# Own step tables for the last two blocks of a fused attention and Mamba-2 kernel, and two Newton chains on VectorE

## The edit

The constants become two kinds of tables, one for stage A and one for stage B. All blocks but the last two keep the old numbers. Block 31's stage A has a table of its own, and stage B one for block 30 and one for block 31. In the latter the scan of chunk c+1 (src) stands ahead of the output of chunk c (y). For block 31 both Newton iterations (layer norm and rms norm), three rounds each, are done by VectorE behind the guess it makes, in three operations a round, in place of GpSimd's four. All uses of a K_ constant become a_of(g) or b_of(g).

```diff
-K_X1T, K_UT, K_DT, K_DAT, K_CUM, K_YT, K_OUT = 3, 9, 15, 25, 27, 30, 0
-K_U = (6, 7)
-K_XBC = (11, 16, 20, 26)
-K_Z = (10, 11, 13, 15)
-K_XSB = (26, 27, 28, 29)
-K_SRC = (1, 5, 9, 13)
-K_CB = (2, 6, 10, 14)
-K_Y = (4, 8, 12, 17)
-K_SUM = (6, 10, 14, 19)
-K_SQ = (8, 12, 16, 21)
+STEPS_A = StepsA(ln=1, x1t=3, u=(6, 7), ut=9, z=(10, 11, 13, 15), xbc=(11, 16, 20, 26), dt=15, dt2=17, dat=25, cum=27,
+                 xsb=(26, 27, 28, 29))
+LAST_A = StepsA(ln=1, x1t=1, u=(4, 5), ut=6, z=(8, 8, 10, 10), xbc=(11, 12, 13, 14), dt=10, dt2=12, dat=18, cum=19,
+                xsb=(19, 20, 20, 21))
+STEPS_B = StepsB(src=(1, 5, 9, 13), cb=(2, 6, 10, 14), y=(4, 8, 12, 17), sum=(6, 10, 14, 19), sq=(8, 12, 16, 21),
+                 rms=22, yn=(27, 28), yt=30)
+NEXT_B = StepsB(src=(2, 6, 10, 14), cb=(3, 7, 11, 15), y=(5, 9, 13, 16), sum=(7, 11, 15, 18), sq=(8, 12, 16, 19),
+                rms=20, yn=(22, 22), yt=23)
+LAST_B = StepsB(src=(1, 3, 6, 9), cb=(2, 5, 8, 11), y=(4, 7, 10, 13), sum=(6, 9, 12, 14), sq=(7, 10, 13, 15),
+                rms=16, yn=(18, 18), yt=19)
...
-def xbc_at(g, m):
-
-    return K_XBC[m] if g < G - 1 else K_XBC[0] + m
+def a_of(g):
+
+    return STEPS_A if g < G - 1 else LAST_A
+
+
+def b_of(g):
+
+    return STEPS_B if g < G - 2 else NEXT_B if g == G - 2 else LAST_B
...
# GpSimd
-                if 0 <= s - 1 < G and K == K_LN + 2:
+                if 0 <= s - 1 < G - 1 and K == STEPS_A.ln + 2:
                     norm(s - 1)
...
-                    if K == K_RMS + 2:
+                    if K == b_of(g).rms + 2 and g < G - 1:
                         root_mean(g)
...
-                if 0 <= s - 1 < G and K_DT + 3 <= K < K_DT + 7:
-                    softplus(s - 1, K - K_DT - 3)
+                if 0 <= s - 1 < G and 1 <= K - a_of(s - 1).dt2 < 5:
+                    softplus(s - 1, K - a_of(s - 1).dt2 - 1)
...
# VectorE
+            def newton(w):
+
+                for _ in range(3):
+                    e.drain()
+                    v.tensor_tensor(w[:, 1, :], w[:, 3, :], w[:, 3, :], ALU.mult)
+                    e.drain()
+                    v.scalar_tensor_tensor(w[:, 1, :], w[:, 1, :], -0.5, w[:, 0, :], ALU.mult, ALU.mult)
+                    e.drain()
+                    ins = v.scalar_tensor_tensor(w[:, 3, :], w[:, 1, :], 1.5, w[:, 3, :], ALU.add, ALU.mult)
+                return ins
...
                     rsqrt_guess(nw, nwi, mv[:, :, 1], 1.0, 1e-5).then_inc(ln_guess, 1)
+                    if g == G - 1:
+                        newton(nw)
+                        e.drain()
+                        v.scalar_tensor_tensor(nw[:, 4, :], mv[:, :, 0], -1.0, nw[:, 3, :], ALU.mult, ALU.mult)\
+                            .then_inc(ln_ready, 1)
...
                         wait(e, xw_ready, n)
+                        if g == G - 1:
+                            e.drain()
                         v.tensor_tensor_scan(lt[:, :, :].rearrange("p h i -> p (h i)"),
...
                 rsqrt_guess(rw, rwi, ms[:, :], 0.25 / C, 1e-5).then_inc(rms_guess, 1)
+                if g == G - 1:
+                    newton(rw).then_inc(rms_ready, 1)
```

More of the change, by code:

```diff
@@ L1 @@
+from collections import namedtuple
 from contextlib import ExitStack
@@ L46 @@
 POOL_LOW = tuple(range(STEPS))
-K_X1T, K_UT, K_DT, K_DAT, K_CUM, K_YT, K_OUT = 3, 9, 15, 25, 27, 30, 0
-K_U = (6, 7)
-K_XBC = (11, 16, 20, 26)
-K_Z = (10, 11, 13, 15)
-K_XSB = (26, 27, 28, 29)
-K_SRC = (1, 5, 9, 13)
-K_CB = (2, 6, 10, 14)
-K_Y = (4, 8, 12, 17)
-K_SUM = (6, 10, 14, 19)
-K_SQ = (8, 12, 16, 21)
+StepsA = namedtuple("StepsA", "ln x1t u ut z xbc dt dt2 dat cum xsb")
+StepsB = namedtuple("StepsB", "src cb y sum sq rms yn yt")
+STEPS_A = StepsA(ln=1, x1t=3, u=(6, 7), ut=9, z=(10, 11, 13, 15), xbc=(11, 16, 20, 26), dt=15, dt2=17, dat=25, cum=27,
[8 more added lines that the diff above has]
+                rms=16, yn=(18, 18), yt=19)
+K_OUT = 0
 K_XT = (13, 19)
 K_XB = 4
-K_RMS = 22
-K_YN = (27, 28)
-K_LN = 1
 K_BN = 20
@@ L123, in fills_at @@
     A, Bk, O = s - 1, s - 2, s - 3
+    a, b = a_of(A), b_of(Bk)
     if K == K_OUT and 0 <= O < G:
@@ L126, in fills_at @@
     if 0 <= A < G:
-        if K == K_X1T:
+        if K == a.x1t:
             out += [("x1T", A, 0), ("x1T", A, 1)]
-        if K == K_UT:
+        if K == a.ut:
             out += [("uT", A, 0), ("uT", A, 1)]
-        if K == K_DAT:
+        if K == a.dat:
             out += [("dAT", A, 0)]
-        if K == K_CUM:
+        if K == a.cum:
             out += [("cumT", A, 0)]
         for t in range(QT):
-            if K == K_Z[t]:
+            if K == a.z[t]:
                 out += [("z", A, t)]
         for c in range(QT):
-            if K == K_XSB[c]:
+            if K == a.xsb[c]:
                 out += [("xsB", A, c)]
@@ L142, in fills_at @@
         for c in range(QT):
-            if K == K_CB[c]:
+            if K == b.cb[c]:
                 out += [("cb", Bk, c)]
-            if K == K_Y[c]:
+            if K == b.y[c]:
                 out += [("y", Bk, c)]
-        if K == K_YT:
+        if K == b.yt:
             out += [("yT", Bk, 0), ("yT", Bk, 1)]
@@ L157, in fills_at @@
     if (p := proj_at(s, K)) is not None:
-        b, j, part = p
-        out += [("qk", b * NB + j, 0)] if part == 0 else [("v", b * NB + j, part - 1)]
-    if (b := gate_at(s)) is not None:
+        batch, j, part = p
+        out += [("qk", batch * NB + j, 0)] if part == 0 else [("v", batch * NB + j, part - 1)]
+    if (batch := gate_at(s)) is not None:
         if K == 4:
-            out += [("se1", b, 0)]
+            out += [("se1", batch, 0)]
         if K == 7:
-            out += [("se2", b, 0)]
-    if 0 <= Bk < G and K in K_Y:
-        out += [("st", Bk, K_Y.index(K))]
+            out += [("se2", batch, 0)]
+    if 0 <= Bk < G and K in b.y:
+        out += [("st", Bk, b.y.index(K))]
     return out
@@ L654, in _ @@
                             load_q(h)
-                    if s == G and K == K_X1T + 2:
+                    if s == G and K == LAST_A.x1t + 2:
                         load_last()
@@ L659, in _ @@
                         e.dma_start(og_d[s - 3], og[:, :, :]).then_inc(og_stored, 16)
-                    if K == K_X1T + 1 and 0 <= s - 1 < G - 1:
+                    if K == STEPS_A.x1t + 1 and 0 <= s - 1 < G - 1:
                         e.wait_ge(x1c_done, 2 * (s - 1) + 2)
                         e.dma_start(x1_d[s - 1], x1c[:, :, :]).then_inc(x1_stored, 16)
-                    if K == K_CUM and 0 <= s - 1 < G:
+                    if 0 <= s - 1 < G and K == a_of(s - 1).cum:
                         decay_rows(s - 1)
@@ L829, in step @@
                 if 0 <= g < G:
-                    if K == K_RMS + 2:
+                    if K == b_of(g).rms + 2 and g < G - 1:
                         root_mean(g)
                     for c in range(QT):
-                        if K == K_SRC[c]:
+                        if K == b_of(g).src[c]:
                             sources(g, c)
-                        if K == K_CB[c]:
+                        if K == b_of(g).cb[c]:
                             decays(g, c)
-                        if K == K_SUM[c]:
+                        if K == b_of(g).sum[c]:
                             outputs(g, c)
-                if 0 <= s - 1 < G and K_DT + 3 <= K < K_DT + 7:
-                    softplus(s - 1, K - K_DT - 3)
+                if 0 <= s - 1 < G and 1 <= K - a_of(s - 1).dt2 < 5:
+                    softplus(s - 1, K - a_of(s - 1).dt2 - 1)
                 if s % NB == 1 and s // NB + 1 < B and K == 0:
@@ L906, in stage_a @@
             def stage_a(g, K):
-                if K == K_X1T:
+                if K == a_of(g).x1t:
                     if g == 0:
@@ L921, in stage_a @@
                 for r in range(2):
-                    if K == K_U[r]:
+                    if K == a_of(g).u[r]:
                         e.wait_ge(ln_ready, g + 1)
@@ L928, in stage_a @@
                         ins.then_inc(u_done, 1)
-                if K == K_UT:
+                if K == a_of(g).ut:
                     for h in range(CH):
@@ L935, in stage_a @@
                                      scale=gcol[:, h:h + 1]).then_inc(uT_done, 1)
-                if K == K_DT + 1:
+                if K == a_of(g).dt + 1:
                     e.wait_ge(dtabs_ready, g + 1)
                     e.activation(dtt[:, 2, :], dtt[:, 1, :], ACT.Exp, scale=-1.0).then_inc(dtexp_done, 1)
-                if K == K_DAT - 1:
+                if K == a_of(g).dat - 1:
                     e.wait_ge(dt_ready, g + 1)
@@ L944, in stage_a @@
                     cv = conv_bank(g, m)
-                    if K == xbc_at(g, m):
+                    if K == a_of(g).xbc[m]:
                         e.wait_ge(xbc_filled, g * CM + m + 1)
@@ L950, in stage_a @@
                                      scale=cw[:, m, HALO:TAPS]).then_inc(tap_done, 1)
-                    if K == xbc_at(g, m) + 3:
+                    if K == a_of(g).xbc[m] + 3:
                         n = g * CM + m
```

(34 more changed lines are left out.)

## What the kernel has to compute

```python
# layer 0
q, k, v = wq @ xf + bq, wk @ xf + bk, wv @ xf + bv      # q, k: 32 rows, v: 256
out = softmax(q.T @ k) applied to v;  x = gamma * out + x
# layer 1, u: tokens x 256
u = (u - mu) * rsqrt(var + 1e-5) * norm_g + norm_b
z, xBC, dt = split(u @ in_w.T)                          # 256, 512, 4
dt = softplus(dt + dt_bias)
xBC = silu(causal depthwise conv of 4 taps + conv_b)    # xs 256, B 128, C 128
state = state * exp(dt * A) + (dt * xs) B;  y = state C + Dp * xs
y = y * silu(z);  y = y * rsqrt(mean(y * y) + 1e-5) * rms_w
out = y @ out_w.T
attn = sigmoid(se2_w @ relu(se1_w @ mean(out) + se1_b) + se2_b)
return x + out * attn                                   # attn: one per image, channel
```

## The kernel as it stood

| | |
|---|---|
| time, median of 3 runs | 3107.33 us (3104.92 to 3109.52) |
| the profiled execution's own time | 3107.73 us |
| its span in the profile | 3105.6 us |
| TensorE busy | 2928.8 us, 94% |
| VectorE, ScalarE, GpSimd busy | 2068.1, 1926.2, 1994.4 us |

### One profiled run, no edit

The page is one execution under the profiler, slowest core; times in us unless marked ns, Lnnn a source line. Parts: engine busy times, 40 slices in busy tenths (PEclk is TensorE's granted clock), DMA queues, the critical chain, the costliest instruction groups (busy, mean ns, idle before and its releaser), DMA issues. The chain is left out here.

```text
span 3105.6 us, 62448 instructions
## 1 busy us (share of the span) xinstructions
PE 2928.8 (94%) x20696; PEld 2256.1 (73%) x20696; DVE 2068.1 (67%) x3577; ACT 1926.2 (62%) x3806; POOL 1994.4 (64%) x3087
## 2 busy tenths in 40 slices
PE   6889999999999999999999999999999999999974
PEld 3767777777767777777777777777777777777752
DVE  5556666766766676666776667676766667776653
ACT  2556666666656666666665666666666666666642
POOL 2446665677665676666676666676777667777753
PEclk9999999999999999999999999999999999999985
DMA  3111111111311112122221122112121111112021
GB/s 121 53 32 43 47 58 58 32 49 55 98 71 65 58 65 89 68 78 75 91 84 37 65 72 87 65 68 89 40 90 36 50 64 45 68 50 70 35 96 68
DMA packets 102512, 200.94 MB, mean 65 GB/s; under 512 B 18768, under 2 KB 41936, under 8 KB 97808
## 3 DMA queue, kind: packets, MB, share of 16 engines
q1 hardware_dynamic: 98192, 195.08, 18.5%
q10 hardware_dynamic: 4000, 1.86, 0.2%
HBM read 131.21 MB, written 64.75 MB: 63 GB/s over the span
## 5 line engine op out<-in xcount | busy, mean ns | idle before, releaser
L727 POOL TENSOR_TENSOR p_lo<-p,p_hi 128x512 f16<-128x512 f32 x1024 | 1220.0, 1199 | 737.0 <-ACT p_hi L890 587.7
L883 ACT ACTIVATE p<-p_et 128x512 f32<-128x512 f32 x1024 | 614.6, 600 | 574.6 <-PE p_et L1141 511.1
L1159 PE MATMUL acc<-v_hi,p_hi 128*128 128x257 f16 x4096 | 954.5, 273 | 6.6 <-DVE work L1463 5.6
L1161 PE MATMUL acc<-v_lo,p_hi 128*128 128x256 f16 x4096 | 952.4, 273 | 0.0
L1419 DVE TENSOR_REDUCE maxes<-p_mx 128x1 f32<-128x1024 f32 x508 | 619.3, 1219 | 267.9 <-PE p_mx L1120 267.6
L890 ACT ACTIVATE p_hi<-p 128x512 f16<-128x512 f32 x1024 | 646.2, 631 | 8.3
L1167 PE MATMUL acc<-v_hi,p_lo 128*128 128x257 f16 x4096 | 622.8, 274 | 17.1 <-POOL p_lo L727 17.1
L1159 PEld LDWEIGHTS acc<-v_hi,p_hi 128*128 128x128 f16 x4096 | 403.6, 99 | 133.2 <-issue 71.8
L1161 PEld LDWEIGHTS acc<-v_lo,p_hi 128*128 128x128 f16 x4096 | 400.6, 98 | 103.3 <-issue 43.4
L1167 PEld LDWEIGHTS acc<-v_hi,p_lo 128*128 128x128 f16 x4096 | 399.9, 98 | 70.4 <-POOL p_lo L727 18.3
L1141 PE MATMUL p_et<-qs,kst 98*128 98x256 f16 x2048 | 393.1, 273 | 3.6 <-ACT p L883 2.9
(11 more groups left out here) (214 smaller groups left out, 4139.9 us busy)
## 6 DMA issues: line engine op xcount, KB each, us to landing
work<-rows_d SPq DMA_DIRECT2D x32, 1024.0 KB, 4.9
xin<-in_x_dram SPq DMA_DIRECT2D x48, 512.0 KB, 5.0
xr<-in_x_dram SPq DMA_DIRECT2D x32, 512.0 KB, 3.7
x_d<-x1c SPq DMA_DIRECT2D x31, 512.0 KB, 3.1
og_d<-og SPq DMA_DIRECT2D x29, 512.0 KB, 2.7
mix_x<-x_d SPq DMA_DIRECT2D x25, 512.0 KB, 4.7
mix_o<-og_d SPq DMA_DIRECT2D x24, 512.0 KB, 5.6
out_dram<-mix_o SPq DMA_DIRECT2D x24, 512.0 KB, 3.0
```

The lines of the kernel that those rows point to most:

```text
L727: e.tensor_tensor(p_lo[:, n % RING, :], p32[:, n % P32S, :], p_hi[:, n % RING, :], ALU.subtract).then_inc(lo_pool, 1)
L883: e.activation(p32[:, n % P32S, :], p_et[:, :], ACT.Exp).then_inc(exp_done, 1)
L1159: e.matmul(acc[:, t, 0:C + 1], p_hi[:, r, at:at + P], v_hi[:, 2 * k + kk, 0:C + 1], start=(k == 0 and kk == 0), stop=False)
L1161: e.matmul(acc[:, t, 0:C], p_hi[:, r, at:at + P], v_lo[:, 2 * k + kk, :], start=False, stop=False, skip_group_check=True)
```

## Expected

Only the tail behind block 31's attention changes, where work waits in program order and VectorE limits the gain. Terms 12 + 3 + 2 = 17 us, from 3107.3 to about 3090 us, range 3083 to 3098.

## Timing with the edit

New time over old: 0.9945, so faster.

The changed kernel takes 3089.8 us (median of 6 runs, 3086.72 to 3092.77) beside 3107.02 us (3104.92 to 3109.52) of the kernel before: a ratio of 0.9945, 95% interval 0.9932 to 0.9957. That is 17.2 us less, inside the stated range and 0.2 us from the stated time.

A forecast was written before the change was run, and what follows sets the result against it.

The forecast's parts named there:

- Slot 32: Block 31's normalisation, projection, convolution and softplus beside block 30's scan: 12 us sooner for decay rows and block 30's rms.
- the softplus beside the taps: Block 31, z and dt ahead of the convolution: softplus runs beside its taps, no longer behind them; 8 us more.
- The earlier u: Block 31's u tiles, after waiting for GpSimd's Newton chain: about 4 us sooner with the scan moved behind the statistics.
- The limit: Behind block 31's attention no engine is full; VectorE, doing taps and two blocks' work in one stretch, limits the gain.
- The chunks of block 31: Block 31's scan stage: decay scan goes under TensorE's product, the rest stays in series; 1 us for each of three chunks.
- The last Newton chain: Last rms chain, from the guess's end: 4.1 us on GpSimd, 2.3 on VectorE, so 2 us less.
- The other side: Newton's drains and early taps ahead of block 30's masks hold its scan back, eating the chunk gain too: 3109 us.

## Review

### Why the prediction was right, and where its terms were off

The time was forecast at 3090 us and is 3089.8, and the cause is of the forecast kind: in the tail work waits in program order, and other steps close those waits. The main cause is that block 31's z and dt work now stands ahead of its convolution. With both put back the kernel takes 3097.6 us, 7.8 of the 17.2 us. The three terms of the forecast, though, were 12, 3 and 2 us and measured 10.4, 4.6 and 1.9. Two errors of about 1.6 us cancelled, and what made up the first two terms was not what the prediction counted, so that the hit within 0.2 us is luck.

Two measures are used below. One is the start of block 31's first mask product, with which its scan stage (slot 33) begins. The other is the start of block 30's output product, which TensorE does ahead of that mask's own product. Both are given in microseconds behind VectorE's first operation after the attention.

| kernel | output product of block 30 begins | first mask of block 31 | time, us |
|---|---|---|---|
| before | 61.8 | 68.7 | 3107.0 |
| changed, with z and dt at their old steps | 61.2 | 66.7 | 3097.6 |
| changed, with only dt behind the taps | 54.9 | 61.6 | 3093.6 |
| changed | 51.8 | 58.3 | 3089.8 |

- **Slot 32, block 31's projections and convolution beside block 30's scan (forecast 12, measured 10.4).** The prediction gave 4 us to an earlier u and 8 to the softplus beside the taps. The runs put it otherwise. At the first mask, z ahead of the taps brings 5.1 us, the largest part, the softplus beside them 3.3, and all the rest 2.0. At the start of the output product it is 6.3, 3.2 and 0.6. By the median times z brings 4.1 us and the softplus 3.8. The prediction named z only as a step on the way to dt. What it overlooked is that the z products sit in the two PSUM banks which all small products take in turn: a z that VectorE empties behind three taps stops TensorE for 6.06 us (4.77 in the kernel before). The Trainium skill's page "PSUM — Partial Sum Buffer", in its section on engine against sequencer instructions, says that VectorE's and ScalarE's queues are strictly first in, first out, and that products start and complete in program order. The trace agrees: with z and dt put back, z's tanh began at 3012.36 and VectorE emptied the bank at 3017.21, behind the taps.
- **The earlier u (forecast 4).** u does begin 4.3 us sooner, as forecast, but no such gain is carried to the end of the slot. With z and dt at their old steps u began just as early, and the last silu came 2.1 us later than before (46.0 against 43.9) and the output product 0.6 sooner. The other 1.4 of the 2.0 us above are that product itself, which took 5.2 us in place of 6.6, as the clock rose sooner within it (0.89 from 3041 to 3044, before 0.50). The run with z and dt put back had the lower clock for longer, which can hide up to about 2 us of the gain of u. The earlier u also needs the x1 transposes moved ahead: with the two Newton chains alone, u begins at 10.04 us behind the attention (10.23 before) and the kernel takes 3106.5 us against 3106.3.
- **The limit.** The prediction said that VectorE would limit slot 32. The trace fits that: VectorE is busy for 9.10 of 10 us where the taps run, and the decay rows' copy follows the last silu at once. No run tests it: with the layer norm's Newton chain taken off VectorE again the kernel took 3091.8 us, too near to tell. That no engine is full behind the attention was too strong: TensorE was busy for all of 3000 to 3010 us before.
- **The chunks of block 31 (forecast 3, measured 4.6).** The scan does run beside the y product (the product of the mask and the sources), as forecast, but that gives less than was counted, and the sum had no term for the clock. Putting the old order back costs 4.8 us (24.8 in place of 20.0 us from the first mask to the rms scaling); with TensorE's gap filled by products that nothing reads, in the old order, it is 22.1. So 2.7 us are the clock and 2.1, not 3, the order. In the changed kernel the clock stays up, at 0.95 in place of 0.65, and the y product takes 1.08 us where it took 1.94 with the old order. Those are TensorE's two levels, 2.4 GHz (1.00) and 1.2 GHz (0.50). With the old order TensorE stands still for 1.68 us ahead of the second chunk's product, and by that product or the third chunk's the clock is at 1.2 GHz, in all three profiles with the old order and no added work; with the gap filled it stays at 1.00 over all four chunks. The Trainium skill's page "TensorE: Matmul & The Clock Gate", Part 1, says that the throttled state is the default and activity releases it. By that rule work in the gap should hold the clock up; the runs agree, with 1.00 in place of 0.63.
- **The last Newton chain (forecast 2, measured 1.9).** 4.1 us on GpSimd, 2.2 on VectorE, with nothing else on either engine.
- **The other side (3109 us).** It said that the Newton operations would hold back block 30's masks on VectorE. They do, in the changed kernel too: the first three come 2.6, 3.1 and 2.0 us later than before. With the layer norm's chain on GpSimd block 30's first mask is only 0.7 us later than before, so most of its delay is the chain. The fourth comes 0.4 us later in the changed kernel, so the delay is made up before block 30's norm, and the rest of that path did not follow.

What stays open: how much of the earlier u is carried, and what block 30's closed-up steps bring. With block 30's stage B alone on its old steps, beside block 31's new ones, the kernel does not run to its end, since the engines wait for one another in a circle. So there is no time for it.

### What to carry to other kernels

Where products of two stages share PSUM banks in turn, look for the product whose bank is emptied by an engine that has long work ahead of it in program order: that wait shows as TensorE idle on an operation of the other stage, and another order of the same work can remove it. A chain moved to a faster engine pays only if all that its consumer waits for is ready by then; here the layer norm's chain alone brought its consumer 0.2 us. A mixture of orders can also leave the engines waiting for one another for ever, as block 30's old steps beside block 31's new ones did here. Cost a new order at the clock that it will have: closing gaps on TensorE gave back 2.7 us by the clock and 2.1 by the overlap.

### What the runs showed of the hardware

TensorE's clock differs between profiles of the same code, and the times with it. Slot 32 up to the taps is identical in the changed kernel and in the one with the old scan order, but the latter's profile keeps the lower clock longer. Windows of the changed kernel, then of the other:

```profile
2987.00:2990.00 3.00, 2.81 (x11) 2.17 (x12) 1.98 (x3) 1.90 (x4) 2.80 (x4) 0.59 1.03 422
2990.00:2993.00 3.00, 2.88 (x16) 2.25 (x15) 1.32 (x5) 0.82 (x3) 1.45 (x3) 1.00 1.03 421
```

```profile
2987.00:2990.00 3.00, 2.99 (x12) 1.91 (x11) 2.43 (x4) 0.83 (x2) 1.90 (x2) 0.50 1.02 418
2990.00:2993.00 3.00, 2.85 (x7) 2.20 (x8) 0.69 (x1) 1.14 (x4) 2.51 (x5) 0.50 1.03 421
```

The last silu comes 2.2 us later (42.49 against 40.28 us behind the attention), the first mask 1.7. What made the clock differ there is not shown. So a single profile can't tell effects under about 2 us in such a tail; the same stretch has to be read at the same clock. In the chunks, on the other hand, all four profiles with the new order agree within 0.03 us (19.96 to 19.99 us from first mask to rms scaling), and the clock is at 0.94 to 1.00 over them in all four.
